# Attention beside a feed-forward layer on one core: a block's first step ordered anew on VectorE and ScalarE, and one product moved on TensorE

## The chip, the core and the metric

The kernel runs on 1 core of one Trainium2 chip. The metric is the device time of one execution in microseconds (us). The median of 3 runs stands for a kernel.

## The reference, cut to what matters

The input is 4096 tokens of 256 channels. Three layers follow each other, each behind a layer normalisation of x: half a feed-forward layer, attention in groups of 64 tokens with 16 heads of 16 channels, and half a feed-forward layer with the same weights.

```python
x = x + 0.5 * ffn(layernorm(x))
x = x + attention(layernorm(x))
x = x + 0.5 * ffn(layernorm(x))

def attention(x):                  # groups of 64 tokens
    q, k, v = split(x @ w_qkv)     # 256 channels each
    q, k = rmsnorm(q) * ln_w, rmsnorm(k) * ln_w
    att = softmax(causal(q @ k.T / 4))        # by head
    return (att @ v) @ w_proj

def ffn(x):                        # 8 routed experts, 2 of them for a token, and a shared one
    shared = silu(x @ sg) * (x @ su) @ sd
    routed = sum over the chosen experts of weight * (silu(x @ rg) * (x @ ru) @ rd)
    return shared + routed
```

## The kernel before, in words

Every matrix product is made of three: operands are split into a high part (a copy in the type fp32r, ScalarE) and a low part (the value less its high part, VectorE), and TensorE multiplies high by high, high by low and low by high.

A feed-forward layer is made of blocks of tokens and, in each, 8 chunks of 128 hidden channels. For one chunk TensorE makes `gate` and `up` (six matmuls of 512 columns each), ScalarE takes SiLU of the gate (`silu`), VectorE multiplies the two (`h_product`, tile h_s), ScalarE makes the high part (`h_high`, hh), VectorE the low part (`fused_low`, hl), and TensorE adds the chunk's `down` product to out_p. When a block's 8 chunks are done, VectorE adds out_p to x (`add_shared`).

The change lies in one stage, the fused one. There the attention of 32 tiles of 128 tokens is laid beside the second shared half of the first feed-forward layer (8 blocks) and the first shared half of the second (2 blocks). The stage has 40 steps, counted here from 0; each has two chunks, so a block has four steps, and steps 0, 4, 8 and so on are a block's **first steps** (`c == 0` in the code). In one step five tiles are in work, each at another stage of attention: tile normalisation (`stats` and `normal` on VectorE with a power on GpSimd between them, then `z_transpose`), q, k and v (`qkv`, tile quad; `qk_normal` and `values_low` on VectorE), scores (`scores`; `masked` and `highest` on VectorE, then a subtraction of the maximum on GpSimd and the exponential on ScalarE), values (`prob_transposes`, `values`) and the output (`y_transpose`, `project`, added to x on VectorE). From step 26 on the second layer's input is prepared as well: on TensorE as `prep` (transposes of zn, the **T** steps 29, 33 and 37; the router's product, the **R** steps 30, 34 and 38; a small product in steps 32 and 36), on VectorE as `others` (chains of small operations for step s - 1, called in step s), `banks` and others.

Each engine works through its own list in the order in which the code is written; semaphores alone tie the lists together. What sets the order of a step is `fused_step`, once for TensorE (line 576), once for ScalarE (line 773), once for VectorE (line 1205) and once for GpSimd (line 1398). A wait holds up all that stands behind it on its engine. Those that matter here:

- `scores` (line 553) overwrites quad, and waits until `values_low` (line 1144) has read v from it; `head_transposes` (line 527) waits for `qk_normal` (line 1151), which waits for a power on GpSimd (line 1406).
- `up` waits for `h_product` of the chunk before; `down` waits for `fused_low` of its chunk.
- `values` (lines 568 and 569) waits for `masked` (line 1165), `z_transpose` (line 494) for `normal` (line 1134), `y_transpose` (line 500) for the outputs on VectorE (line 1184), and `prob_transposes` (line 537) for the exponential (line 812), which waits for GpSimd's subtraction (line 1412), and that for `highest` (line 1171).
- the second part of `qkv` (v) waits until the output's addition to x (line 1227) has read quad.
- `prep` in a T or R step waits for `heads_low` (line 1159).

In VectorE's list of a step other than a block's first, `h_product` stands ahead of `qk_normal`, and `values_low` behind it; in a first step of the kernel before, `h_product` stands between `qk_normal` and `values_low`.

Of the kernel before, what the change touches and what calls it, by code (L numbers as in the profile page):

```python
# [28 lines left out]
def program(nc, x_in, w_qkv, ln_w, w_proj, router_w, rg, ru, rd, sg, su, sd, out):  # L29
# [12 lines left out]
    SB = 512  # L42
# [20 lines left out]
    with ExitStack() as ctx:  # L63
# [276 lines left out]
        def _(pe):  # L340
# [235 lines left out]
            def fused_step(s):  # L576
# [28 lines left out]
                if keys is not None:  # L605
                    scores(keys, z, out)
                if c == 0:
                    up(n + 1, b % 2, c + 1, buf, SB)
                if any(block_at(pf, step, pb, c) is not None for step in ("T", "R", "M")):
                    wait(pe, sm["a_pl"], probs + 1 if probs is not None else upto(s, -LAG["probs"]))  # L610
                    wait(pe, sm["a_qkl"], upto(s, 1 - LAG["z"]))
                    prep(pf, pb, c)
                if c:
                    up(n + 1, b % 2, c + 1, buf, SB)
                if probs is not None:
# [57 lines left out]
        def _(act):  # L673
# [99 lines left out]
            def fused_step(s):  # L773
# [14 lines left out]
                if z is not None:  # L788
# [6 lines left out]
                    values_high(z)  # L795
                h_high(n, SB)
                silu(n + 1, SB)
                if z is not None:
                    heads_high(z)
                prep(pf, pb, c)  # L800
                if 0 <= refill < NCH:
# [41 lines left out]
        def _(dve):  # L843
# [291 lines left out]

            def values_low(t):
                dve.wait_ge(sm["a_vh"], t + 1)
                q = t % VDEEP
                for g in range(2):
                    for r in range(2):  # L1140
                        src = quad[64 * g:64 * g + 64, 1, 0:C].rearrange("p (j r d) -> p j r d", r=2, d=HD)[:, :, r, :]
                        o = 32 * g + HD * r
                        rows = slice(64 * r, 64 * r + 64)
                        last = v.tensor_tensor(vv[rows, q, :, 1, o:o + HD], src, vv[rows, q, :, 0, o:o + HD], ALU.subtract)  # L1144
                last.then_inc(sm["a_vl"], 1)

# [58 lines left out]
            def fused_step(s):  # L1205
# [8 lines left out]
                if s == 0:  # L1214
                    half_low(0, NEB - 1, NCH - 1)
                others(s - 1, 0)
                prev = before(phase, b) if phase == "s1" or b else ("s1", NB - 1)
                if s == 0:
                    for j in range(ETILES[1]):
                        expert_row(0, NEB - 1, j)  # L1220
                elif c == 0:
                    add_shared(0 if prev[0] == "s1" else 1, *prev)
                if ahead is not None and c:
                    normal(ahead)
                if out is not None:
                    dve.wait_ge(sm["a_x"], out + 1)
                    v.tensor_tensor(xtile(out), quad[:, 1, C:2 * C], xtile(out), ALU.add).then_inc(sm["a_o"], 1)
                if probs is not None:
                    row_sums(probs)
                    inverse_sums(probs)  # L1230
# [3 lines left out]
                if z is not None:  # L1234
                    dve.wait_ge(sm["a_sq"], 2 * z + 2)
                    wait(dve, sm["a_qr"], z)
                    v.tensor_scalar(qke[:, :], ssq[:, :], 1.0 / C, RMS_EPS, ALU.mult, ALU.add).then_inc(sm["a_qke"], 1)
                if c:
                    h_product(n, SB)
                if z is not None:  # L1240
                    qk_normal(z)
                if not c:
                    h_product(n, SB)
                if z is not None:
                    values_low(z)
                others(s - 1, 1)
                fused_low(n)
                if z is not None:
# [3 lines left out]
                if ahead is not None and not c:  # L1252
                    stats(ahead)
                if keys is not None:
                    highest(keys)
                h_product(n + 1, SB)
                if ahead is not None and not c:
                    normal(ahead)
                banks(s)
# [483 lines left out]
```

## Time and profile before

| | |
|---|---|
| median of 3 runs (lowest, highest) | 2156.45 us (2149.70, 2159.97) |
| the profiled execution: its time, its span | 2151.81 us, 2150.1 us |
| mean granted TensorE clock over the span | 0.986 |
| TensorE matmuls busy | 2106.3 us, 98% |
| VectorE, ScalarE, GpSimd busy | 1387.1 us, 960.5 us, 425.5 us |
| fused stage, 686 to 1315 us: matmuls busy, VectorE busy | 598.77 us and 509.05 us of 629 us, clock 0.95 |

The profile is of one execution; the span runs from its first instruction to its last. In rows of the timeline the first number is the start in us, the second the length, then engine, line, operation and tiles; "x4" is the number of instructions merged, and brackets hold the engine's idle time just before and what ended it. Matmuls overlap each other, so that the length of one is more than the time from its start to the start of the next. The granted clock of TensorE (PEclk) is given as a share of 2.4 GHz; 0.50 is 1.2 GHz.

### The profile page before, as it was taken

The numbers are of one execution on the slowest core, as the hardware profiler recorded it, in microseconds if no ns is written. First come the engines' busy times: TensorE is split into PE (matmuls) and PEld (weight loads), VectorE is DVE, ScalarE is ACT, GpSimd is POOL, SyncE is SP. The second block draws the span as 40 slices with busy tenths as digits, with TensorE's granted clock in tenths as the row PEclk, the third lists the DMA queues.
The fourth block names the chain that finished last, engine by engine and source line by source line (L and its number), as shares of the span: only waits on it lengthen the run. The fifth ranks groups of instructions, "written<-read, shape, count | busy, mean of one in ns | idle before, by whom it ended". The sixth has DMA issues, their size and how long they took to land.

```text
span 2150.1 us, 37545 instructions
## 1 busy us (share of the span) xinstructions
PE 2106.3 (98%) x13844; PEld 1927.8 (90%) x13844; DVE 1387.1 (65%) x3108; ACT 960.5 (45%) x1910; POOL 425.5 (20%) x369
## 2 busy tenths in 40 slices
PE   8999999999999999999999999999999999999999
PEld 7888899999998788888887888888999999988888
DVE  7666556666664788888887876666466666633333
ACT  4233335555553555555555443333355555522222
POOL 3423211122112121111122323332112121200000
PEclk9999999999999999999998889999999999999999
DMA  9231225464445434444344432221244444441010
GB/s 275 93 116 58 74 63 142 127 156 98 104 107 159 117 95 109 113 118 102 95 107 119 118 80 91 79 90 49 70 104 106 110 102 105 112 134 59 30 60 20
DMA packets 295975, 218.69 MB, mean 102 GB/s; under 512 B 69241, under 2 KB 276525, under 8 KB 295792
## 3 DMA queue, kind: packets, MB, share of 16 engines
q1 hardware_dynamic: 278128, 194.92, 32.2%
q0 software_dynamic: 17664, 21.38, 5.6%
q8 instruction: 110, 1.80, 0.4%
q14 instruction: 73, 0.60, 0.1%
HBM read 129.48 MB, written 93.23 MB: 104 GB/s over the span
## 4 chain that ended last, share of the span: by engine, by line
PE 88%; DVE 7%; issue 2%; SPq 1%; ACT 1%; DMA 1%; POOL 1%; another core or an unknown queue 0%; DVEq 0%; ACTq 0%
PE gate_up_p L345 29%; PE quad L345 24%; PE out_p L383 22%; PE misc L383 4%; PE quad L553 2%; PE quad L568 2%; PE misc L537 1%; PE quad L569 1%; PE misc L409 1%; DVE h_s L1032 1%; PE misc L401 1%; DVE vv L1144 1%; PE misc L418 1%; PE misc L420 1%; DVE den_a L1194 1%
## 5 line engine op out<-in xcount | busy, mean ns | idle before, releaser
L345 PE MATMUL gate_up_p<-zh,w 128*128 128x512 f32 (+2 forms) x2368 | 710.2, 362 | 0.5 <-DVE zl L1322 0.5
L722 ACT CAST hh<-h_s 128x512 fp32r<-128x512 f32 (+2 forms) x511 | 276.0, 540 | 732.6 <-DVE h_s L1032 680.5
L345 PE MATMUL quad<-zh,w 128*128 128x512 f32 (+2 forms) x1728 | 481.9, 346 | 0.0
L345 PEld LDWEIGHTS gate_up_p<-zh,w 128*128 128x128 f32 x2368 | 433.4, 190 | 50.4 <-issue 2.0
L383 PE MATMUL out_p<-w,hh 128*128 128x256 f32 x2808 | 460.8, 283 | 4.6 <-DVE hl L1048 2.6
L383 PEld LDWEIGHTS out_p<-w,hh 128*128 128x128 f32 x2808 | 405.6, 190 | 27.8 <-DVE hl L1048 5.2
L345 PE MATMUL gate_up_p<-zl,w 128*128 128x512 f32 (+2 forms) x1184 | 425.3, 359 | 0.4 <-issue 0.4
L1048 DVE TENSOR_TENSOR hl<-h_s,hh 128x512 fp32r<-128x512 f32 (+2 forms) x431 | 247.2, 573 | 135.9 <-ACT hh L722 119.8
L1032 DVE TENSOR_TENSOR h_s<-gate_up_p,sg_s 128x512 f32<-128x512 f32 (+2 forms) x296 | 178.5, 603 | 237.0 <-PE gate_up_p L345 229.3
L345 PEld LDWEIGHTS quad<-zh,w 128*128 128x128 f32 x1728 | 308.5, 188 | 24.7
L345 PE MATMUL quad<-zl,w 128*128 128x512 f32 (+2 forms) x864 | 295.4, 342 | 0.0
L1032 DVE TENSOR_TENSOR h_s<-quad,sg_s 128x512 f32<-128x512 f32 (+2 forms) x215 | 122.9, 572 | 225.6 <-PE quad L345 163.4
L1459 POOL DMA_INDIRECT y_d<-eo,tmeta x80 | 129.0, 1613 | 615.5 <-DVE eo L931 600.8
L345 PEld LDWEIGHTS gate_up_p<-zl,w 128*128 128x128 f32 x1184 | 225.4, 190 | 20.2
L711 ACT ACTIVATE sg_s<-gate_up_p 128x512 f32<-128x512 f32 (+2 forms) x296 | 156.3, 528 | 165.3 <-PE gate_up_p L345 154.0
L383 PE MATMUL out_p<-w,hl 128*128 128x256 f32 x1404 | 226.4, 280 | 0.0
L383 PEld LDWEIGHTS out_p<-w,hl 128*128 128x128 f32 x1404 | 194.0, 191 | 0.0
L345 PEld LDWEIGHTS quad<-zl,w 128*128 128x128 f32 x864 | 162.7, 188 | 11.5
L711 ACT ACTIVATE sg_s<-quad 128x512 f32<-128x512 f32 (+2 forms) x216 | 108.5, 502 | 126.4 <-PE quad L345 99.9
L1436 POOL DMA_INDIRECT slots_d<-zn,slot_i x128 | 126.4, 988 | 181.5 <-DVE zn L1025 137.7
L705 ACT CAST w<-stage 128x384 fp32r<-128x384 f32 x256 | 131.1, 512 | 22.2 <-DMA stage<-in_L_ffn_rd 20.3
L954 DVE TENSOR_TENSOR w<-stage,w 128x384 fp32r<-128x384 f32 x256 | 140.4, 549 | 0.0
(187 smaller groups left out, 2516.5 us busy)
## 6 DMA issues: line engine op xcount, KB each, us to landing
stage<-in_L_ffn_rg SPq DMA_DIRECT2D x128, 128.0 KB
stage<-in_L_ffn_ru SPq DMA_DIRECT2D x128, 128.0 KB
stage<-in_L_ffn_rd SPq DMA_DIRECT2D x128, 128.0 KB
heads_d<-qkh SPq DMA_DIRECT2D x128, 128.0 KB
q_t<-heads_d SPq DMA_DIRECT2D x32, 384.0 KB, 4.6
k_t<-heads_d SPq DMA_DIRECT2D x64, 192.0 KB, 4.7
slots_d<-empty SPq DMA_DIRECT2D x16, 662.5 KB, 7.4
zh_d<-zh SPq DMA_DIRECT2D x16, 512.0 KB
```

Of the source, the lines that this page charges most:

```text
L345: last = pe.matmul(dst, a, b, start=(k == 0), stop=(k == 3 * n - 1))
L383: last = pe.matmul(out[:, j // 2, o:o + C], a[:, par, cols], w[:, hi, :], start=(c == 0 and i == 0 and j % 2 == 0), stop=(c == NCH - 1 and ...
L553: last = pe.matmul(quad[0:rows, j // 4, o:o + P].rearrange("p (r c) -> p r c", r=2), queries[:, at:at + rows], k_t[:, j, :, own], start=(g ...
L568: pe.matmul(quad[:, j // 4, o:o + P], ph[:, j, :], vv[:, q, j, :, :].rearrange("p a c -> p (a c)"), start=True, stop=False)
L705: nc.scalar.copy(W[buf_of(f, u)][:, 0, j, o:o + HALF_PIECE], stage[:, j % 2, o:o + HALF_PIECE]).then_inc(sm["wh_done" if o else "wh_half"], 1)
L711: nc.scalar.activation(sg_s[:, n % 2, 0:ncol], gate_p[bank_of(n)][:, 0:ncol], ACT.Silu).then_inc(sm["silu_done"], 1)
L722: nc.scalar.copy(hh[:, n % 2, 0:ncol], h_s[:, n % 2, 0:ncol]).then_inc(sm["hh_done"], 1)
L954: last = v.tensor_tensor(w[:, 1, j, cols], stage[:, j % 2, cols], w[:, 0, j, cols], ALU.subtract)
L1032: v.tensor_tensor(h_s[:, n % 2, 0:ncol], up_p[bank_of(n)][:, 0:ncol], sg_s[:, n % 2, 0:ncol], ALU.mult).then_inc(sm["h_done"], 1)
L1048: v.tensor_tensor(hl[:, n % 2, 0:ncol], h_s[:, n % 2, 0:ncol], hh[:, n % 2, 0:ncol], ALU.subtract).then_inc(sm["hl_done"], 1)
L1436: g.indirect_dma_start(out=slots_d[f], out_offset=bass.IndirectOffsetOnAxis(ap=slot_i[:, c, t:t + 1], axis=0), in_=zn[:, k % 2, j, :], in_ ...
L1459: g.indirect_dma_start(out=y_d[f], out_offset=bass.IndirectOffsetOnAxis(ap=tmeta[:, q, j:j + 1], axis=0), in_=eo[:, par, j, :], in_offset= ...
```

## The change

In a block's first step, VectorE does half of `values_low` ahead of `qk_normal` and half behind it, and `h_product` behind both; `fused_low` of the first chunk and the tile normalisation stand ahead of `highest`; ScalarE makes `h_high` behind `heads_high`. In every step from 1 on, `others(s - 1, 0)` stands behind the addition of the output to x. In the T and R steps TensorE makes the second chunk's `up` ahead of `prep`.

```diff
 # TensorE
-                if c == 0:
-                    up(n + 1, b % 2, c + 1, buf, SB)
+                up(n + 1, b % 2, c + 1, buf, SB)
                 if any(block_at(pf, step, pb, c) is not None for step in ("T", "R", "M")):
                     wait(pe, sm["a_pl"], probs + 1 if probs is not None else upto(s, -LAG["probs"]))
                     wait(pe, sm["a_qkl"], upto(s, 1 - LAG["z"]))
                     prep(pf, pb, c)
-                if c:
-                    up(n + 1, b % 2, c + 1, buf, SB)
                 if probs is not None:
                     values(probs, z, keys, out)
 # ScalarE
-                h_high(n, SB)
+                if c:
+                    h_high(n, SB)
                 silu(n + 1, SB)
                 if z is not None:
                     heads_high(z)
+                if not c:
+                    h_high(n, SB)
 # VectorE
-            def values_low(t):
+            def values_low(t, groups=(0, 1)):
                 dve.wait_ge(sm["a_vh"], t + 1)
                 q = t % VDEEP
-                for g in range(2):
+                for g in groups:
...
-                last.then_inc(sm["a_vl"], 1)
+                if groups[-1]:
+                    last.then_inc(sm["a_vl"], 1)
...
-                others(s - 1, 0)
...
                 if out is not None:
                     dve.wait_ge(sm["a_x"], out + 1)
                     v.tensor_tensor(xtile(out), quad[:, 1, C:2 * C], xtile(out), ALU.add).then_inc(sm["a_o"], 1)
+                if s:
+                    others(s - 1, 0)
...
+                if z is None or c:
+                    h_product(n, SB)
+                if z is not None and c:
+                    qk_normal(z)
+                    values_low(z)
+                elif z is not None:
+                    values_low(z, (0,))
+                    qk_normal(z)
+                    values_low(z, (1,))
+                    h_product(n, SB)
+                others(s - 1, 1)
                 if c:
-                    h_product(n, SB)
-                if z is not None:
-                    qk_normal(z)
-                if not c:
-                    h_product(n, SB)
-                if z is not None:
-                    values_low(z)
-                others(s - 1, 1)
-                fused_low(n)
+                    fused_low(n)
                 if z is not None:
                     heads_low(z)
                 if keys is not None:
                     masked(keys)
                 if ahead is not None and not c:
                     stats(ahead)
+                if not c:
+                    fused_low(n)
+                if ahead is not None and not c:
+                    normal(ahead)
                 if keys is not None:
                     highest(keys)
                 h_product(n + 1, SB)
-                if ahead is not None and not c:
-                    normal(ahead)
```

The three places in the lists of instructions follow. First VectorE in a first step, from the mean square of q and k (qke) to the outputs (y_s); qk is `qk_normal`, vv `values_low`, h_s `h_product`, hl `fused_low`, qkl `heads_low`, p_s `masked`, ast, amv and ave `stats`, smax `highest`, azn `normal`. Before:

```order
L1237 TENSOR_SCALAR qke<-ssq 128x2
L1151 SCALAR_TENSOR_TENSOR qk<-quad,qkr,lnw 128x256 x2
L1032 TENSOR_TENSOR h_s<-gate_up_p,sg_s 128x512
L1144 TENSOR_TENSOR vv<-quad,vv 64x8x16 x4
L1116 TENSOR_TENSOR hl<-h_s,hh 128x512
L1159 TENSOR_TENSOR qkl<-misc,qkh 128x512
L1165 TENSOR_TENSOR p_s<-quad,causal 128x1024
L1124 BN_STATS ast<-x 128x6
L1126 BN_AGGR amv<-ast 128x2
L1128 TENSOR_SCALAR ave<-amv 128x1
L1171 TENSOR_REDUCE smax<-p_s 128x16
L1032 TENSOR_TENSOR h_s<-gate_up_p,sg_s 128x512
```

The list goes on with the tile normalisation (azn). The same place with the change:

```order
L1144 TENSOR_TENSOR vv<-quad,vv 64x8x16 x2
L1152 SCALAR_TENSOR_TENSOR qk<-quad,qkr,lnw 128x256 x2
L1144 TENSOR_TENSOR vv<-quad,vv 64x8x16 x2
L1032 TENSOR_TENSOR h_s<-gate_up_p,sg_s 128x512
L1160 TENSOR_TENSOR qkl<-misc,qkh 128x512
L1166 TENSOR_TENSOR p_s<-quad,causal 128x1024
L1124 BN_STATS ast<-x 128x6
L1126 BN_AGGR amv<-ast 128x2
L1128 TENSOR_SCALAR ave<-amv 128x1
L1116 TENSOR_TENSOR hl<-h_s,hh 128x512
L1134 TENSOR_SCALAR azn<-x,amv,ard 128x256
L1172 TENSOR_REDUCE smax<-p_s 128x16
```

v's low parts now end ahead of h_s, and hl and azn stand ahead of the maximum.

Second, TensorE in step 29, a T step, from the last scores on; zn is what `prep` transposes, gate_up_p is `up`. Before:

```order
L553 MATMUL quad<-k_t,q_t 66x128
L401 MATMUL misc<-ident,zn 128x128 x8
L345 MATMUL gate_up_p<-zh,w 128x512
L345 MATMUL gate_up_p<-zl,w 128x512
L345 MATMUL gate_up_p<-zh,w 128x512 x2
L345 MATMUL gate_up_p<-zl,w 128x512
L345 MATMUL gate_up_p<-zh,w 128x512
L568 MATMUL quad<-vv,ph 128x128
```

With the change:

```order
L553 MATMUL quad<-k_t,q_t 66x128
L345 MATMUL gate_up_p<-zh,w 128x512
L345 MATMUL gate_up_p<-zl,w 128x512
L345 MATMUL gate_up_p<-zh,w 128x512 x2
L345 MATMUL gate_up_p<-zl,w 128x512
L345 MATMUL gate_up_p<-zh,w 128x512
L401 MATMUL misc<-ident,zn 128x128 x8
L568 MATMUL quad<-vv,ph 128x128
```

The transposes now stand between `up` and `values`.

Third, VectorE in step 27 with the change, where `others` has eleven operations (lines 861 to 882, the first five shown); x is the output's addition:

```order
L1128 TENSOR_SCALAR ave<-amv 128x1
L1134 TENSOR_SCALAR azn<-x,amv,ard 128x256
L1228 TENSOR_TENSOR x<-quad,x 128x256
L861 TENSOR_TENSOR lnd<-st 128x4
L862 TENSOR_TENSOR lnm<-st 128x4
L863 TENSOR_TENSOR lnv<-st 128x4
L865 TENSOR_TENSOR lndd<-lnd 128x4
L866 TENSOR_SCALAR mean<-lnm 128x4
```

The row sums (den_a) follow behind line 882. Before, lines 861 to 882 stood between ave and azn, and azn, x and den_a followed each other.

## Rows read from the trace of the kernel before

**Rows 1.** windows, seven stretches: length, busy us by engine, PEclk (third from the end)
```profile
715.28:718.70 3.42, 3.42 (x14) 2.93 (x13) 2.82 (x3) 0.54 (x1) 1.09 (x1) 0.50 0.48 160
...
1025.90:1036.14 10.24, 10.24 (x41) 9.38 (x40) 7.61 (x12) 1.97 (x4) 2.45 (x2) 0.50 0.56 140
1138.54:1152.19 13.65, 13.65 (x54) 12.53 (x54) 5.23 (x9) 2.67 (x4) 3.73 (x3) 0.50 0.58 132
...
1302.38:1305.79 3.41, 3.41 (x12) 2.83 (x12) 1.18 (x3) 0.00 (x0) 2.50 (x4) 0.50 0.30 103
sum 58.02, PE 58.02 PEld 52.46 DVE 31.22 ACT 9.29 POOL 14.31; mean PE 8.29 PEld 7.49 DVE 4.46 ACT 1.33 POOL 2.04
```

**Rows 2.** who waited, TensorE, 686 to 1315 us: total, times, longest
```profile
PE quad L553 <- DVE vv L1144: 9.6, 9, 1.1
```

**Rows 3.** timeline, step 12 up to its scores: start, length, engine, line
```profile
812.75 1.06 ACT L770 CAST vv<-quad 64x128 fp32r<-64x128 f32 x4
814.43 0.88 DVE L1151 SCALAR_TENSOR_TENSOR qk<-quad,qkr,lnw 128x256 f32<-128x256 f32 x2 [0.81 <-POOL qkr L1406]
815.82 1.19 DVE L1144 TENSOR_TENSOR vv<-quad,vv 64x128 fp32r<-64x128 f32 x4
817.15 1.57 PE L553 MATMUL quad<-k_t,q_t 96*128 96x128 f32 x16 [1.13 <-DVE vv L1144]
```

**Rows 4.** timeline, the same step after its scores
```profile
820.65 1.22 DVE L1171 TENSOR_REDUCE smax<-p_s 128x16 f32<-128x1024 f32 x1
820.80 0.55 POOL L1391 TENSOR_TENSOR ard<-ave,mhalf 128x1 f32<-128x1 f32 x1 [6.41 <-DVE ave L1128]
821.95 1.90 POOL L1412 TENSOR_TENSOR p_s<-p_s,smax 128x1024 f32<-128x1024 f32 x1 [0.59 <-DVE smax L1171]
822.38 1.62 DVE L1134 TENSOR_SCALAR azn<-x,amv,ard 128x256 f32<-128x256 f32 x1
824.05 0.44 PE L494 MATMUL misc<-ident,azn 128*128 128x128 f32 x2 [0.59 <-DVE azn L1134]
824.80 1.06 ACT L812 ACTIVATE p_s<-p_s 128x1024 f32<-128x1024 f32 x1
826.43 1.06 PE L537 MATMUL misc<-ident,p_s 128*128 128x128 f32 x8
```

**Rows 5.** line 1134, the tile normalisation: least, median, most ns
```profile
L1134 DVE TENSOR_SCALAR azn<-x,amv,ard x32: 405/414/1620, 689.8 to 1241.2; 128x256 f32<-128x256 f32 x32
```

**Rows 6.** timeline, a GpSimd power beside a low-part subtraction, then alone
```profile
56.17 0.69 DVE L1048 TENSOR_TENSOR hl<-h_s,hh 128x512 fp32r<-128x512 f32 x1 [0.69 <-ACT hh L722]
56.40 1.99 POOL L1421 TENSOR_TENSOR rstd<-vare,mhalf 128x8 f32<-128x8 f32 x1
85.96 1.67 POOL L1421 TENSOR_TENSOR rstd<-vare,mhalf 128x8 f32<-128x8 f32 x1 [5.83 <-DVE vare L882]
```

**Rows 7.** timeline, TensorE at preparation products, steps 29, 30 and 38
```profile
1118.55 1.06 PE L401 MATMUL misc<-ident,zn 128*128 128x128 f32 x8 [1.12 <-DVE qkl L1159]
1120.61 0.39 PE L345 MATMUL gate_up_p<-zh,w 128*128 128x512 f32 x1
1137.87 0.25 PE L418 MATMUL misc<-router,zh 128*128 128x16 f32 x1 [1.13 <-issue]
1300.41 0.28 PE L418 MATMUL misc<-router,zh 128*128 128x16 f32 x1 [0.21 <-DVE pl L1233]
```

**Rows 8.** timeline, step 27
```profile
1072.44 0.15 DVE L861 TENSOR_TENSOR lnd<-st 128x4 f32<-128x4 f32 x1
1072.60 0.55 POOL L1391 TENSOR_TENSOR ard<-ave,mhalf 128x1 f32<-128x1 f32 x1 [3.77 <-DVE ave L1128]
1074.68 1.21 DVE L1194 TENSOR_REDUCE den_a<-p_s 128x16 f32<-128x1024 f32 x1
1078.94 1.19 DVE L1144 TENSOR_TENSOR vv<-quad,vv 64x128 fp32r<-64x128 f32 x4
1080.27 1.57 PE L553 MATMUL quad<-k_t,q_t 96*128 96x128 f32 x16
```

More of the change, by code:

```diff
@@ L1227, in fused_step @@
                     v.tensor_tensor(xtile(out), quad[:, 1, C:2 * C], xtile(out), ALU.add).then_inc(sm["a_o"], 1)
+                if s:
+                    others(s - 1, 0)
                 if probs is not None:
```

## The prediction

> **What bounds the kernel now.** I read the page's busy times first: TensorE is at work for 98% of the span, so that only its stalls and its clock can give time back. Then the windows by clock: seven stretches, all in the fused stage, 58.02 us together, ran at 0.50 of the clock, 1.2 GHz instead of 2.4 [rows 1]. TensorE was busy all through them, so each cost about half its length, 29.0 us in all. Then TensorE's waits in the fused stage: the largest group by far is the scores waiting for v's low parts, 9.6 us in 9 waits [rows 2], eight of which are the eight first steps that have a tile in this place, of 1.13 or 1.14 us each. Last the timeline of one first step and of three preparation steps.
>
> The reader should put the last two views side by side. The scores of step 12 stood 1.13 us because VectorE did the first chunk's h_product between the q/k normalisation and v's low parts [rows 3]. In steps 29, 33, 30 and 34 TensorE stood 1.12 or 1.13 us in front of a preparation product, behind a low part of q and k [rows 7]. Of the seven stretches at 1.2 GHz, three began within 2 us of such a stall of the scores (steps 8, 24 and 36: 3.41, 10.24 and 10.24 us), two during the router's product behind such a stall (steps 30 and 34, 13.65 us each), one behind the router's product of step 38, which had stood only 0.21 us (3.41 us), and one behind a wait for a DMA (3.42 us) [rows 1, 7]. No step without one of these lost the clock.
>
> **First steps, up to the scores.** Nothing is added or taken away: VectorE, ScalarE and TensorE have the same instructions before and after, and GpSimd's and the DMA queues' lists stay as they are. VectorE sits idle 0.81 us in front of the normalisation, for a GpSimd power [rows 3]. ScalarE has v's high parts at 812.75 + 1.06 = 813.81. Half of the four low parts, 1.19 / 2 = 0.60 us, then runs to 814.43, just when the power lands: this half is free. The normalisation keeps its time, 814.43 + 0.88, about 815.33, and the other half ends at 815.93, where it ended at 817.01 before. The scores start 0.14 us behind it as before, at 816.07 for 817.15: **1.08 us** earlier. The h_product moves from 815.2 to 815.9; what waits for it is the second up, which cannot start before the scores' 1.4 us are over, so the move costs nothing, and ScalarE's high part, which now stands behind SiLU and the heads' copy, that is, behind work that is earlier than before. If that cover were gone the second up would stand up to 0.7 us.
>
> **First steps, behind the scores.** The mask, the values and the down product come 1.08 us earlier with the scores. The tile normalisation took 1.62 us beside GpSimd's subtraction and held up TensorE 0.59 us [rows 4], where its median is 0.41 us [rows 5]. In its new place, ahead of the maximum, the subtraction has not begun, so the 0.59 us go. But the maximum now waits for it, and behind the maximum stand the subtraction, the exponential and TensorE's transposes of the probabilities. GpSimd's power follows the statistics, at 819.72 instead of 820.80; it takes 0.55 us, but now the low part hl runs on VectorE at the same time. Elsewhere a power that began beside such a subtraction took 1.99 us where it takes 1.67 alone, 0.32 us more [rows 6]. So: power done at 820.6, normalisation 0.41 to 821.05, maximum 1.22 to 822.3, subtraction 1.90 to 824.3, exponential 1.06 to 825.4, transposes at 825.5 instead of 826.43 [rows 4]. A first step gives **0.9 us**; TensorE could have come 1.08 + 0.59 = 1.67 us earlier, so a new stall of some 0.7 us, shared with the transposes of y, takes the rest. The bounds are 0.5, if y's multiplication is held by the subtraction too, and 1.67. Six such steps have no moved preparation: 5.4 us. In steps 32 and 36 the moved chain (below) eats most of it: 0.4 us for both.
>
> The Trainium skill, "SBUF — State Buffer", section "Who interferes with whom", has a rule that speaks against this place: the port pair that VectorE and GpSimd share is an exclusive lock, and the one that comes later waits for the whole instruction of the other. By it the power would wait for the end of hl, about 0.5 us and not 0.32, and the sum below would be 1.2 us smaller. The trace agrees that the two get in each other's way (0.32 us); the sum goes by the row.
>
> **Up ahead of the preparation products.** From the end of the T step's transposes (1119.61) to the end of the last up matmul (1121.00) are 1.4 us [rows 7], more than the 1.12 or 1.13 us of the stall, so up covers it whole, and nothing that up waits for is late. Preparation then ends 0.3 us later on TensorE, and the values come 1.1 us earlier. Of this I count 0.8 in step 29, where the exponential and a weight's copy on ScalarE come next, and 1.1 in step 30: 1.9 us. Steps 37 and 38 stood 0.97 and 0.21 us: 0.7 with a loss for the moved chain.
>
> **The moved chain.** Before, the small preparation operations of step 27 ran while VectorE would have waited for the tile's power; now the normalisation waits for it bare (1072.60 + 0.55 = 1073.15), then takes 0.41 us and the addition to x about as much, and only then comes the chain, some 1.5 us: it began at 1072.44 and was over 0.8 us ahead of the row sums, which had these two before them. The row sums start at 1075.5 for 1074.68 [rows 8]. All behind them is 0.85 us later. v's low parts ended at 1080.13 and the scores started at 1080.27: there were 0.1 us to spare. TensorE's waits for the addition to x go, but TensorE only arrives earlier at scores that are 0.85 us later. Steps 27, 31 and 35 lose **0.85 us each**, 2.6 us. In steps 33 and 34 the chain is a little shorter, 0.7, and comes off the 1.12 of the moved up: 0.85 gained in both. Sum of the direct terms: 5.4 + 0.4 + 1.9 + 0.7 + 0.85 - 2.6 = **6.7 us**, with bounds 2 and 13.
>
> **The clock.** Six of the seven stretches, 58.02 - 3.42 = 54.6 us, followed a stall that the change takes away or a router's product. At 2.4 GHz they would be 27.3 us shorter. I don't count on all of it. The router's product stays, and step 38 shows a fall behind it with hardly a stall [rows 7]. I take half a chance for each of the three R steps, at the mean of the three stretches there (10.24 us, so 5.1 lost): 7.7 us stay. Steps 27, 31 and 35 get new stalls of 0.5 to 0.8 us around the scores, less than those that were followed by a fall: a quarter each at 5.1: 3.8. That leaves 27.3 - 11.5 = **15.8 us**. Bounds: 0 and 27.3.
>
> **Sum.** 6.7 + 15.8 = 22.5; 2151.81 - 22.5 = 2129.3. The median of the runs lies 4.6 us over the profiled execution and the three runs 10.3 us apart, which is the size of two stretches at 1.2 GHz more or less; I forecast 2130.
>
> **Rivals.** (a) The clock falls as often as before, at other places: then only the direct 6.7 us are left, 2145 from the profiled time, 2149 from the median. For it: of the twelve stalls of 1.12 us or more in first, T and R steps seven were followed by no fall, so the link is loose, and the router's product stays. Against it: no stretch lies in a step that has neither. 0.20. (b) VectorE bounds the whole preparation: in all of steps 27 and 31 to 36 the chain is 0.85 us late and nothing of the moved up is seen there; 0.85 in 33 and 34 and the 0.4 turn into losses of 0.85 in each of four steps, 4.7 us worse: 2134 to 2137. For it: 0.1 us to spare [rows 8]; against it: the T and R stalls are 1.1 us [rows 7]. 0.08. (c) Slower: the new stall of 0.7 us in front of the probabilities' transposes, with y's transposes beside it, is followed by a fall of the clock in each of the eight first steps. At 5.1 us each that is 41 us, while the scores' stretches (23.9 us, 11.9 lost) and the direct 6.7 go: 2151.8 + 41 - 18.6 = 2174. It decides from the point where that stall reaches the 1.1 us of those that were followed by a fall; against it, the 0.57 to 0.59 us that stood there in four first steps [rows 4] were never followed by one. 0.04. The forecast has 0.68.
>
> **How the numbers follow.** Low end: direct 13 and clock 25 off, 2114. High end: case (a) between its two values, 2147. A measurement of this kernel tells about 0.5%, 10.8 us. Faster by more than that is nearly all of the forecast (0.65 of 0.68), (b) (0.07) and, with luck in the direct terms, some of (a) (0.07): 0.79. The same: 0.17. Slower: 0.04.
>
> **What would show it.** In the new profile the wait of the scores for v's low parts should be gone from first steps (under 0.2 us each), the tile normalisation should have no 1.62 us in it, the T and R stalls should be under 0.3 us, and a new stall of 0.4 to 0.9 us should stand in front of the transposes of y or the probabilities. Step 27's scores should wait for v's low parts by 0.5 us or more. The stretches at 0.50 should come to some 20 to 30 us. I am wrong if they are still near 55 us, or if first steps are not shorter by 0.5 us or more.

## The result and the profile after

The changed kernel takes **2138.31 us** (median of five runs, 2134.61 to 2141.90) against 2156.45 us (five runs, 2149.70 to 2159.97, the three given above among them): ratio 0.9923, 95% interval 0.9898 to 0.9947, 18.1 us faster. On a second chip it was 2137.39 against 2153.11 us, 0.9935 (0.9914 to 0.9957). The profiled run took 2141.90 us with a span of 2140.2.

First the clock: the windows of the changed kernel at 1.2 GHz, those that answer to [rows 1] (length, busy us of TensorE, its weight loads, VectorE, ScalarE and GpSimd; granted clock; DMA share; GB/s), with the sum of all eight.

```profile
1076.06:1079.47 3.41, 3.41 (x14) 2.83 (x14) 2.70 (x3) 0.58 (x2) 0.00 (x0) 0.50 0.46 144
...
1171.64:1175.05 3.41, 3.41 (x14) 2.83 (x12) 2.91 (x6) 2.14 (x3) 1.37 (x2) 0.50 0.43 133
1216.01:1222.84 6.83, 6.83 (x30) 6.44 (x30) 3.17 (x7) 1.95 (x3) 1.60 (x1) 0.50 0.43 109
...
1287.69:1297.93 10.24, 10.24 (x47) 10.04 (x46) 3.92 (x8) 0.62 (x1) 5.34 (x6) 0.50 0.24 84
...
sum 37.53, PE 37.37 PEld 33.73 DVE 22.41 ACT 8.69 POOL 9.21; mean PE 4.67 PEld 4.22 DVE 2.80 ACT 1.09 POOL 1.15
```

They come to 37.53 us, where before had 58.02 [rows 1]; no first step has one any more but step 32. This profile is the slowest of the five runs. A measure for all runs is the span times one minus the mean granted clock, which is half of the time at 1.2 GHz and so the most that the clock can have cost, called the lost clock below: 12.4 us on average over the five runs of the changed kernel, 25.9 to 27.6 us for the kernel before on four other chips.

Then what TensorE waited for in the fused stage (total, times, longest).

```profile
PE misc L527 <- DVE qk L1152: 5.5, 9, 1.2
PE quad L500 <- DVE y_s L1185: 5.4, 8, 0.8
PE quad L553 <- DVE vv L1144: 3.2, 6, 0.5
PE gate_up_p L345 <- DVE h_s L1032: 2.3, 2, 2.0
```

The scores' wait of 9.6 us in 9 places [rows 2] is down to 3.2 in 6, none of them in a first step. In its place stand waits for the q/k normalisation, for y and for h_product. So the profile shows two things at once: the first steps are better, the preparation steps worse. Step 12 in the timeline, for [rows 3, 4]:

```profile
815.86 0.58 DVE L1144 TENSOR_TENSOR vv<-quad,vv 64x128 fp32r<-64x128 f32 x2 [0.24 <-ACT vv L767]
816.46 0.88 DVE L1152 SCALAR_TENSOR_TENSOR qk<-quad,qkr,lnw 128x256 f32<-128x256 f32 x2
817.36 0.60 DVE L1144 TENSOR_TENSOR vv<-quad,vv 64x128 fp32r<-64x128 f32 x2
818.11 1.58 PE L553 MATMUL quad<-k_t,q_t 96*128 96x128 f32 x16
821.60 0.68 DVE L1116 TENSOR_TENSOR hl<-h_s,hh 128x512 fp32r<-128x512 f32 x1
821.76 0.93 POOL L1399 TENSOR_TENSOR ard<-ave,mhalf 128x1 f32<-128x1 f32 x1 [5.37 <-DVE ave L1128]
822.73 0.41 DVE L1134 TENSOR_SCALAR azn<-x,amv,ard 128x256 f32<-128x256 f32 x1 [0.45 <-POOL ard L1399]
823.06 1.21 DVE L1172 TENSOR_REDUCE smax<-p_s 128x16 f32<-128x1024 f32 x1
826.27 0.43 DVE L1185 TENSOR_TENSOR y_s<-y_s,rden 128x256 f32<-128x256 f32 x1
826.75 0.44 PE L500 MATMUL quad<-ident,y_s 128*128 128x128 f32 x2 [0.71 <-DVE y_s L1185]
827.40 1.09 PE L537 MATMUL misc<-ident,p_s 128*128 128x128 f32 x8 [0.21 <-ACT p_s L812]
```

The scores wait for nothing. The normalisation takes 0.41 us where it took 1.62; but the power beside hl takes 0.93 us instead of 0.55 [rows 4], and TensorE stands 0.71 us in front of y's transposes and 0.21 in front of the probabilities'.

Step 27, for [rows 8]: the normalisation, the addition to x, the first and last operation of the moved chain, the row sums, and TensorE behind them.

```profile
1067.20 0.42 DVE L1134 TENSOR_SCALAR azn<-x,amv,ard 128x256 f32<-128x256 f32 x1 [0.66 <-POOL ard L1399]
1067.53 0.42 DVE L1228 TENSOR_TENSOR x<-quad,x 128x256 f32<-128x256 f32 x1
1067.86 0.16 DVE L861 TENSOR_TENSOR lnd<-st 128x4 f32<-128x4 f32 x1
...
1069.36 0.17 DVE L882 TENSOR_SCALAR vare<-msq 128x4 f32<-128x4 f32 x1
1069.44 1.22 DVE L1195 TENSOR_REDUCE den_a<-p_s 128x16 f32<-128x1024 f32 x1
...
1073.86 0.66 PE L527 MATMUL misc<-ident,qk 128*128 128x128 f32 x4 [0.71 <-DVE qk L1152]
1075.05 1.94 PE L553 MATMUL quad<-k_t,q_t 96*128 96x128 f32 x16 [0.54 <-DVE vv L1144]
```

VectorE stands 0.66 us for the power, and the chain of 1.6 us comes only behind it. TensorE stands 0.71 + 0.54 us, and 1 us later the clock falls. In step 38 VectorE stood even longer in front of the addition, with the chain behind it:

```profile
1281.77 0.42 DVE L1228 TENSOR_TENSOR x<-quad,x 128x256 f32<-128x256 f32 x1 [2.57 <-PE quad L345]
1282.11 0.16 DVE L1018 TENSOR_SCALAR den<-wexp 128x4 f32<-128x4 f32 x1
...
1283.22 1.21 DVE L1195 TENSOR_REDUCE den_a<-p_s 128x16 f32<-128x1024 f32 x1
...
1285.71 0.68 DVE L1032 TENSOR_TENSOR h_s<-gate_up_p,sg_s 128x512 f32<-128x512 f32 x1
...
1286.44 0.51 PE L345 MATMUL gate_up_p<-zh,w 128*128 128x512 f32 x1 [1.96 <-DVE h_s L1032]
```

The chain could have run in these 2.57 us. It made the row sums and h_product late, TensorE stood 1.96 us (0.81 us in this place in the kernel without the moved chain, A and B below), and the longest stretch at 1.2 GHz follows at 1287.69.

### The profile page after: what moved, and what is told of

It is laid out like the page before. It is cut to its first block, busy times and chain, and to the rows that moved or that the text cites. A ratio compares the mean times of both kernels' runs of the same rounds, so it can differ in the third digit from the quotient of the medians.

```text
span 2140.2 us, 37542 instructions
## 1 busy us (share of the span) xinstructions
PE 2097.8 (98%) x13844; PEld 1918.3 (90%) x13844; DVE 1381.3 (65%) x3108; ACT 960.4 (45%) x1910; POOL 428.0 (20%) x369
## 4 chain that ended last, share of the span: by engine, by line
PE 86%; DVE 7%; issue 2%; POOL 1%; ACT 1%; DMA 1%; SPq 1%; another core or an unknown queue 0%; DVEq 0%; ACTq 0%; POOLq 0%
PE gate_up_p L345 28%; PE quad L345 24%; PE out_p L383 21%; PE misc L383 4%; PE quad L553 2%; PE quad L568 1%; PE misc L537 1%; PE misc L409 1%; PE quad L569 1%; DVE p_s L1166 1%; PE misc L420 1%; PE misc L418 1%; DVE h_s L1032 1%; PE misc L401 1%; POOL p_s L1420 1%
## 5 line engine op out<-in xcount | busy, mean ns | idle before, releaser
L345 PEld LDWEIGHTS quad<-zl,w 128*128 128x128 f32 x864 | 162.7, 188 | 11.4
```

Source lines behind the costliest of these rows:

```text
L345: last = pe.matmul(dst, a, b, start=(k == 0), stop=(k == 3 * n - 1))
```

## The experiments

The change has three parts: the order of first steps (A), the up product ahead of the preparation products (B) and the preparation chain behind the addition to x (C). Chips differ a little, so each ratio is to the kernel before on the same chip; "lost" is the measure above, for the runs of that kernel.

| kernel | median us | ratio (95%) | mean clock | lost us |
|---|---|---|---|---|
| before, four chips | 2146.5 to 2153.1 | 1 | 0.987 to 0.988 | 25.9 to 27.6 |
| A alone | 2133.5 | 0.9931 (0.9907 to 0.9956) | 0.9949 | 11.0 |
| B alone | 2130.5 | 0.9925 (0.9898 to 0.9951) | 0.9935 | 13.9 |
| C alone | 2152.1 | 1.0008 (0.9989 to 1.0028) | 0.9892 | 23.3 |
| A and B | 2121.9 | 0.9883 (0.9853 to 0.9913) | 0.9970 | 6.4 |
| A and B, again | 2127.5 | 0.9892 (0.9867 to 0.9917) | 0.9960 | 8.5 |
| A, B and C (the change), again | 2137.4 | 0.9935 (0.9914 to 0.9957) | 0.9942 | 12.5 |
| A and B, statistics first | 2125.2 | 0.9866 (0.9843 to 0.9889) | 0.9952 | 10.2 |
| the same, again | 2123.0 | 0.9861 (0.9834 to 0.9888) | 0.9946 | 11.4 |
| before, filled | 2139.9 | 0.9940 (0.9918 to 0.9962) | 0.9949 | 11.0 |
| before, filled in first steps | 2144.7 | 0.9965 (0.9948 to 0.9983) | 0.9924 | 16.3 |
| before, filled in preparation steps | 2148.0 | 0.9984 (0.9966 to 1.0003) | 0.9897 | 22.2 |
| the same, long ahead of the router | 2140.9 | 0.9968 (0.9949 to 0.9988) | 0.9939 | 13.0 |

**The parts.** The up product, from the kernel before:

```
-                if c == 0:
-                    up(n + 1, b % 2, c + 1, buf, SB)
+                up(n + 1, b % 2, c + 1, buf, SB)
                 if any(...):
...
                     prep(pf, pb, c)
-                if c:
-                    up(n + 1, b % 2, c + 1, buf, SB)
```

The chain, from the kernel before (in VectorE's fused step):

```
-                others(s - 1, 0)
...
                 if s == 0:
+                    others(s - 1, 0)
...
                     v.tensor_tensor(xtile(out), quad[:, 1, C:2 * C], xtile(out), ALU.add).then_inc(sm["a_o"], 1)
+                if s:
+                    others(s - 1, 0)
```

A alone is the changed kernel with both of these taken back; A and B is the changed kernel with the second taken back. What was expected of A, of B, of C and of A and B, in this order:

> Only the first-step order on VectorE and ScalarE; up and the moved chain stay as they were before the change. Theory 1 (each freed stall is worth its own length, and the clock falls that stood behind it go with it): eight first steps give 1.1 us each (8.8), steps 0 and 4 lose 1.5 us together, and the clock of steps 8, 24 and 36 comes back (some 7.5 us); the falls in steps 30, 34 and 38 stay. 2156.5 - 14.8, so about 2142 us (2137 to 2147), with no wait of the scores for v's low parts in a first step. Theory 2 (the first steps' gain is lost again before the end of the stage, what decides is the clock in the preparation steps): 2150 us or more.

> Only the up product ahead of the preparation products. Theory 1 (the router's product loses the clock because of the 1.1 us stall in front of it): steps 30 and 34 keep 2.4 GHz, worth 6.8 us each, and 3.6 us of stalls go: 2156.5 - 17, about 2140 us. Theory 2 (the router's product loses the clock by itself): only the stalls go, 2153 us, and the stretches at 1.2 GHz still begin in steps 30 and 34.

> Only the preparation chain moved behind the addition to x. Theory 1 (the chain makes VectorE late for the row sums and all behind them): steps 27, 31, 33, 35, 36 and 37 are 0.4 to 0.7 us longer each, and a clock fall or two may be added: 2156.5 + 3 to 8, about 2161 us. Theory 2 (the move is harmless, since VectorE waits there for the q/k power anyway): 2156 us. Theory 3 (the addition to x, now earlier, helps TensorE): TensorE's 2.4 us of waits for x go, 2154 us.

> The changed kernel with the preparation chain back ahead of the addition to x, so the first-step order and the up product alone. Theory 1 (the chain costs): steps 27, 31, 33, 35, 36 and 37 give back 0.4 to 0.7 us each, and the stretches at 1.2 GHz in steps 27, 31 and 35 (1.7 us lost in each) go: 2138.3 - 8, about 2130 us (2125 to 2134). Theory 2 (harmless): 2138 us. Theory 3 (the chain's move is part of the gain): over 2141 us.

Between the medians, A gave 14.4 us (Theory 1: 14.8), B 17.3 (Theory 1: 17) and C lost 4.3; as a ratio C's loss is 1.7 us, with an interval from 2.4 gained to 6 lost, which leaves only Theory 3 unlikely. A and B without C gave 25.9 us, 0.9883 of before where the change had 0.9923 and 0.9935 (Theory 1). The stretches that A left are those expected, in steps 30, 34 and 38, and one each in steps 6 and 33. In B's profile, though, steps 30 and 34 each still have one, as Theory 2 said, of 3.41 us where before had 13.65:

```profile
1136.36:1139.77 3.41, 3.41 (x16) 3.12 (x15) 2.70 (x5) 1.12 (x2) 1.82 (x2) 0.50 0.35 83
1214.87:1218.28 3.41, 3.41 (x14) 3.09 (x13) 2.26 (x5) 1.33 (x2) 0.00 (x0) 0.50 0.18 62
```

They begin 2.2 and 2.4 us behind the router's last product, and TensorE had no stall over 0.1 us in the 5 us before them. So B's time is that of Theory 1, and its mechanism is shown in part only.

TensorE's waits show what C does. C alone:

```profile
PE quad L553 <- DVE vv L1144: 12.3, 14, 1.1
PE misc L527 <- DVE qk L1151: 5.5, 9, 1.2
```

A and B, where the two are almost gone:

```profile
PE quad L500 <- DVE y_s L1185: 6.1, 9, 1.2
...
PE misc L527 <- DVE qk L1152: 1.1, 4, 0.3
...
PE quad L553 <- DVE vv L1144: 0.5, 1, 0.5
```

In step 27 of that kernel the chain runs while the power does, and the normalisation waits for nothing:

```profile
1065.82 0.15 DVE L861 TENSOR_TENSOR lnd<-st 128x4 f32<-128x4 f32 x1
...
1067.40 0.41 DVE L1134 TENSOR_SCALAR azn<-x,amv,ard 128x256 f32<-128x256 f32 x1
1067.73 0.42 DVE L1228 TENSOR_TENSOR x<-quad,x 128x256 f32<-128x256 f32 x1
1068.06 1.21 DVE L1195 TENSOR_REDUCE den_a<-p_s 128x16 f32<-128x1024 f32 x1
```

Step lengths, worked out from the timeline as the distance between the first SiLUs of two steps, tell the rest; a star is the second profile of the changed kernel (or, in the last two columns, of that kernel) where the clock fell in the first.

| step | before | A, B, C | A, B | A, B, statistics first |
|---|---|---|---|---|
| 0 | 7.59 | 8.46 | 8.52 | 7.59 |
| 4 | 8.59 | 9.23 | 9.23 | 8.37 |
| 12 | 18.90 | 17.75 | 17.75 | 17.15 |
| 27 | 17.51 | 18.26* | 17.49 | 17.51 |
| 31 | 18.96 | 20.01* | 19.34 | 18.96 |
| 32 | 20.87 | 21.46* | 20.59 | 20.08 |
| 35 | 18.51 | 19.26* | 18.43 | 18.49* |
| 37 | 15.32 | 16.04 | 15.20 | 15.11 |

C costs 0.7 to 0.9 us in each of the steps 27, 31, 32, 35 and 37 in company of A and B, and alone as much (step 27 18.25 us, step 35 19.23, step 37 16.19); there some clock came back (23.3 us lost for 25.9), by chance as far as the runs tell.

**The clock.** A frees stalls and B frees stalls, so their gain in clock could come from work that is earlier or from TensorE no longer standing. The next kernels separate the two: the kernel before gets products whose results nobody reads, in the place of the stall.

```
+            def fill(n, count):
+                wait(pe, sm["h_done"], bank_before(n) + 1)
+                for _ in range(count):
+                    pe.matmul(up_p[bank_of(n)][:, :], ones[:, :], hh[:, 1, :], start=True, stop=True)
...
+                if s >= 8 and c == 0:
+                    fill(n + 1, 4)
                 if keys is not None:
                     scores(keys, z, out)
...
+                if s in (29, 30, 33, 34, 37):
+                    fill(n + 1, 4)
                 if any(...):
```

> The kernel before the change, with four products of 512 columns (their results are overwritten by the second up product) put into TensorE's list right ahead of the scores of the first steps 8 to 36 and of the preparation products of steps 29, 30, 33, 34 and 37, where it otherwise stands 1.0 to 1.1 us. Nothing comes earlier by this; TensorE works 0.9 us of the wait instead of standing. Theory 1 (the falls to 1.2 GHz come from TensorE standing there): the falls of steps 8, 24, 30, 34 and 36 go, and the time lies 15 us or more under before, 2131 us or less where before has 2147. Theory 2 (they come from the kind of work in these steps, the router's product above all): the falls stay, the time is that of before within 4 us.

> The kernel before the change with the four filling products in the first steps 8 to 36 only. Nothing comes earlier. Theory 1 (each fall belongs to the standing right ahead of it): the falls of steps 8, 24 and 36 go, worth about 8 us, those of steps 30 and 34 stay: 0.996 of before, mean clock from 0.988 to 0.992. Theory 2 (what TensorE did in the steps ahead counts for the falls in steps 30 and 34 too, since the first-step order alone got 15 of 26 us back): 0.993 of before or less.

> The kernel before the change with the four filling products in steps 29, 30, 33, 34 and 37 only. Theory 1 (the standing ahead of the router's product takes the clock there): the falls of steps 30 and 34 go, worth up to 13 us, those of steps 8, 24 and 36 stay: 0.994 of before. Theory 2 (the router's product takes the clock by itself, as the fall left in step 34 of the filled kernel suggests): under 5 us, 0.998 of before.

Step 12 of the filled kernel, TensorE:

```profile
816.38 1.20 PE L579 MATMUL gate_up_p<-hh,ones 128*128 128x512 f32 x4
817.58 1.57 PE L553 MATMUL quad<-k_t,q_t 96*128 96x128 f32 x16
```

The four products stand where the stall of 1.13 us was, and the step is as long as before (18.89 us for 18.90). Yet the kernel is 13 us faster, 2 less than expected, and of the falls named only that of step 34 stayed: Theory 1 but for that step. Filled in first steps alone it is 7.5 us faster, and no first step has a fall in the profile: Theory 1 (0.996 expected, 0.9965 measured). That is as much as A has beyond what its steps gave: in A's own profile six first steps are 1.15 us shorter, step 36 1.2 (16.72 for 17.92 in the filled kernel, where the clock held), step 32 0.3, steps 0 and 4 longer by 1.6, in all 6.8 of its 14.4 us; 7.6 remain. The kept profiles, one execution of each run, agree: first steps whose scores stood 1.13 or 1.14 us had a stretch at 1.2 GHz in 13 of 40 cases (five profiles), those without this stall in 1 of 72 (nine profiles; the one is step 32 of the changed kernel, behind a wait of 1.20 us for the q/k normalisation). In preparation steps alone the filling gave 3.4 us, nearer to Theory 2 (0.998; measured 0.9984, an interval that reaches 1). The windows of the filled kernel, and the first of the router's products there, show why:

```profile
1217.38:1227.62 10.24, 10.24 (x41) 9.37 (x40) 3.76 (x8) 1.95 (x3) 1.90 (x1) 0.50 0.59 127
```

```profile
1215.14 0.25 PE L418 MATMUL misc<-router,zh 128*128 128x16 f32 x1 [0.16 <-issue]
```

That is step 34. The router's product had begun at 1215.14 after a stall of 0.16 us, and the clock fell all the same, 0.3 us behind the last of these products. (With preparation steps alone filled it fell so in step 30, and step 34 kept the clock.) But B, which puts the six products of up there instead of four, lost 13.9 us of clock, not 22.2. So a further kernel filled twelve products ahead of the router's:

```
-                if s in (29, 30, 33, 34, 37):
-                    fill(n + 1, 4)
+                if s in (29, 30, 33, 34, 37, 38):
+                    fill(n + 1, 12 if s in (30, 34, 38) else 4)
```

> As the kernel with filling products in the preparation steps alone, but with twelve products of 512 columns (2.8 us, as many as the up product has columns) ahead of the router's product of steps 30, 34 and 38, so that each of these steps is 1.7 to 2.8 us longer, 6 us in all. Theory 1 (the up product ahead of the router gave more clock than four products because TensorE's array works longer right ahead of the narrow products): mean clock 0.993 as with up alone, where four products gave 0.990, and a time of about 2147. Theory 2 (it is something else, such as what follows the router's product): mean clock 0.990 and a time of about 2154.

(Its comparison with up is wrong in one point: up has six such products, 1.4 us [rows 7], so twelve are twice as many.) Mean clock 0.9939 in twelve runs, where four products gave 0.9897 in twelve: Theory 1. Steps 30 and 34 were 21.70 and 21.42 us long without a fall, where the kernel before had 26.32 and 26.38 with one; against four products (20.29 and 20.00 in profiles where the clock held) they are 1.4 us longer each. So work that is thrown away, and lengthens two steps by 1.4 us, leaves the kernel 0.3% faster than before (0.9949 to 0.9988). That the kernel loses less clock with more wide products ahead of the router is shown by these means. Why is not: twelve also leave TensorE no stall there, where four leave 0.16 us, and up changes what follows the router as well. A stall is not needed for a fall, since with up ahead there is none either and B's profile has the two stretches above. Counted over all fourteen profiles, steps 30 and 34 had a stretch in 8 of 8 cases behind a stall of 1.13 or 1.14 us, in 2 of 4 with four products, in 5 of 14 with up ahead and in none of 2 with twelve. TensorE in step 30:

```profile
1135.28 2.96 PE L579 MATMUL gate_up_p<-hh,ones 128*128 128x512 f32 x12
```

**What is left in first steps.** The stall for y, the power beside hl, and steps 0 and 4. From A and B:

```
-                if c:
+                if c or z is None:
                     h_high(n, SB)
...
-                if not c:
+                if not c and z is not None:
                     h_high(n, SB)
...
+                if ahead is not None and not c:
+                    stats(ahead)
                 if keys is not None:
                     masked(keys)
-                if ahead is not None and not c:
-                    stats(ahead)
-                if not c:
+                if z is None and not c:
                     fused_low(n)
                 if ahead is not None and not c:
                     normal(ahead)
+                if z is not None and not c:
+                    fused_low(n)
```

> The changed kernel itself, beside the others of this call on one chip. Before gave 2147.8 us on the chip of the last call, 8.6 less than on the first chip. Theory 1 (moving the preparation chain costs, alone and in company): 2130 us, 8 over the 2121.9 of the order without it. Theory 2 (it costs no more than the 1.7 us it showed alone): 2124 us.

> The order without the moved chain, and in first steps the tile statistics ahead of the mask and the tile normalisation ahead of the low part hl; in steps 0 and 4, which have no tile for v, ScalarE's high part ahead of the second SiLU as before the change. Theory 1 (in first steps the power beside hl and the late y are what is left): the power takes 0.55 us again instead of 0.93, the maximum ends 0.6 us earlier, the stall ahead of y's transposes falls from 0.7 to 0.2 us or less, and steps 0 and 4 give back 1.5 us: 2121.9 - 5.5, about 2116 us. Theory 2 (the mask, now 0.3 to 0.5 us later, passes its delay on): steps 0 and 4 alone, 2120 us. Rival on the clock: with fewer stalls nothing more is gained there, since only 6 us are left.

> The order without the moved chain once more, on one chip with the next: 0.988 of before, as in its first runs.

> The first-step order with the statistics ahead of the mask, without the moved chain. Steps 0 and 4 were 1.7 us and eight first steps 0.6 us each shorter in the profile (6.5 us). Theory 1 (that holds): 0.985 of before, 6 us under the kernel above. Theory 2 (the clock takes it back, as in its first runs, where the mean clock was 0.995 against 0.997): the same as the kernel above within 3 us.

Step 12 of this kernel:

```profile
818.50 1.23 DVE L1166 TENSOR_TENSOR p_s<-quad,causal 128x1024 f32<-128x1024 f32 x1
818.65 0.55 POOL L1399 TENSOR_TENSOR ard<-ave,mhalf 128x1 f32<-128x1 f32 x1 [3.81 <-DVE ave L1128]
819.64 0.40 DVE L1134 TENSOR_SCALAR azn<-x,amv,ard 128x256 f32<-128x256 f32 x1
819.96 0.69 DVE L1116 TENSOR_TENSOR hl<-h_s,hh 128x512 fp32r<-128x512 f32 x1
820.56 1.21 DVE L1172 TENSOR_REDUCE smax<-p_s 128x16 f32<-128x1024 f32 x1
823.77 0.42 DVE L1185 TENSOR_TENSOR y_s<-y_s,rden 128x256 f32<-128x256 f32 x1
```

The power beside the mask takes its 0.55 us, the normalisation finds it done, and TensorE's stall for y is gone, while the values now wait 0.21 us for the mask; a first step takes 17.15 us for 17.75, steps 0 and 4 are back. On the chip where this ran beside the change itself it took 2125.19 us (2120.49 to 2126.90) against 2137.39 (2136.20 to 2143.74); beside A and B 2122.99 (2118.39 to 2124.12) against 2127.54 (2125.89 to 2132.65). As ratios the theories of the first run were 0.985 and 0.987, and 0.9866 does not tell them apart. In the second the steps promised 6.5 us and 4.6 came: between the two theories, since the clock lost more (11.4 us for 8.5). Both profiles of this kernel have a stretch of 6.83 us in step 30, 0.8 and 0.6 us behind the router's last product, with up's six products right ahead of the router and no stall of TensorE over 0.1 us in the 5 us before. In the second:

```profile
1130.20:1137.03 6.83, 6.83 (x30) 6.53 (x30) 3.24 (x7) 2.01 (x4) 3.48 (x2) 0.50 0.62 136
```

So wide products ahead make the fall rarer, and do not end it.

The change once more, 16 us under before, misses both numbers expected of it, which were set for a faster chip; as ratios they were 0.992 and 0.989, and 0.9935 is beyond Theory 1: C costs some 10 us in company, at most 4 to 6 of it in clock (12.5 us lost for 6.4 and 8.5) and the rest in steps: those of the table, and step 38, 17.17 us in the second profile of the change for 15.37 without C, each with one stretch of 3.41 us. The order with the statistics first is the fastest kernel here, 0.986 of before.

## Why the prediction held, and where its steps did not

The forecast was 2130 us, 22.5 us under the profiled execution; measured were 2138.3, 18.1 us under the median of before, inside the range. It held by its clock term; of the direct terms little came (below), and the wide range took the difference up. The rivals: (a), no gain in clock, falls with the lost clock of 12.4 us for some 26; (b), VectorE in the preparation as the bound, is in part what C made: its 2134 to 2137 lies nearer to 2138.3 than the forecast, and its losses came in steps 27, 31, 32, 33, 35 and 37, but up's gain was seen in step 29; (c), a fall in each first step, did not come. Of the signs only the stretches are off, 37.5 us in this profile for 20 to 30; over the five runs they were 25 us on average (twice the lost clock).

- **First steps.** Forecast 0.9 us each, measured 1.15 (17.75 for 18.90). The mechanism is as told: half of the low parts hidden behind the power, scores without a wait and 1.07 us earlier (1.08 forecast; 6.94 us behind the step's first SiLU for 8.01), a new stall of 0.71 + 0.21 us. The transposes of the probabilities come 16.23 us after the step's first SiLU (827.40 - 811.17) where they came 17.29 after it (826.43 - 809.14): 1.06 us earlier for the 0.9 forecast.
- **Power beside hl.** Forecast 0.32 us, measured 0.38 (0.93 for 0.55). The Trainium skill, "SBUF — State Buffer", section "Who interferes with whom", would have the power wait for hl's end at 822.28 and end at 822.83 (an estimate with the 0.55 us of [rows 4]); it ended at 822.69. The measured delay lies between the row of before and the rule, nearer to the row. But the row itself is not a fixed price: there the same sum gives 56.17 + 0.69 + 1.67 = 58.53, and the power ended at 58.39 [rows 6]. Both ended 0.14 us ahead of the rule, so that the delay goes with how much of hl is left when the power starts, 0.46 us there and 0.52 here.
- **ScalarE's high part behind the second SiLU.** The step that failed is "what waits for it ... behind work that is earlier than before". In steps 0 and 4 there is no tile for v, and nothing is earlier. There the high part came behind the second SiLU and the down product waited, 0.64 us in step 0; these two steps lost 0.87 + 0.64 = 1.5 us, which no term held. With the high part back ahead of the second SiLU there, in the kernel with the statistics first, steps 0 and 4 took 7.59 and 8.37 us again.

```profile
658.29 0.71 PE L383 MATMUL out_p<-w,hh 128*128 128x256 f32 x4 [0.64 <-DVE hl L1116]
```

- **Up ahead of preparation.** In step 29 the stall of 1.12 us is gone and the step 0.96 us shorter (18.07 for 19.03; 0.8 forecast). In the other steps C hides it; with B alone step 33 is 1.10 us shorter (18.10 for 19.20) and step 37 0.45 (14.87 for 15.32).
- **The moved chain.** Steps 27, 31 and 35 lost 0.75, 1.05 and 0.75 us (2.6 forecast, 2.55 measured). The step that failed is that the others lose little: in 32 the change lost 0.6 us and in 36 it gained 0.1 at most (17.83 and 18.01 us for the 17.92 of the filled kernel), where 0.4 was to be gained in both; step 37 lost 0.7, and step 33, where the scores still waited 0.54 us, lost 0.5, where 0.85 was to be gained in 33 and 34. I had reckoned the chain's length against the stall that up frees, and not seen that VectorE first stands for the projection (2.57 us in step 38) and that h_product, far behind the chain, then holds the next up. So the direct terms are about 1 us and not 6.7: 6.9 from six first steps and 0.96 from step 29, some 1 us from steps 30 and 34 (only roughly, since before lost the clock there), less 1.5 for steps 0 and 4, 2.55, 0.6, 0.7 and 0.5 for the others, and 2 for steps 38 and 39 (27.1 us together in the second profile of the change for 25.1 before, each with one stretch of 3.41 us). That is under the lower bound of 2.
- **The clock.** Forecast 15.8 us. The lost clock fell from some 26 to 12.4 us, so that the clock gave some 14 at most; on the second chip the ratio gives 14.0 us, and less the 1 of the steps that leaves 13. The size was about right. The cause was right for first steps: filling their stalls gave 7.5 us with nothing earlier. For the R steps it was half right: filling the stall with four products gave little, twelve gave more (lost clock 13.0 us for 22.2), and with up ahead the clock still fell in 5 of 14 cases without a stall. So the stall alone is not the cause there; that how much TensorE does ahead of the router counts is likely, and not shown apart from the rest.

What stays open: why first steps 8, 24 and 36 lost the clock before and 12, 16 and 20, with the same stall, did not; the place of falls differs between profiles of one kernel, so that single falls are read as chance here and only means are used. What would give back the 10 us of clock that the fastest kernel still loses was not tried.

## What to carry to other kernels

Where TensorE is the bound, a stall of one microsecond can cost more through its clock than through its length: read the stretches at 1.2 GHz beside the waits, and judge them by the mean over many runs. Wide products right ahead of narrow ones that lose the clock made the falls rarer here, and did not end them: try it, and judge it by the mean clock. Moving small operations behind a wait is free only if nothing was waiting there to be filled: look at what an in-order engine did during the wait before, for that is the work that now comes late.

## What the runs showed of the hardware

- Products whose results are thrown away made the kernel 0.6% faster (0.9940, 0.9918 to 0.9962), with the steps no shorter: mean granted clock 0.9949 for 0.9877.
- First steps in which TensorE stood 1.13 or 1.14 us ahead of the scores lost the clock in 13 of 40 cases, the others in 1 of 72.
- In steps 30 and 34 TensorE lost the clock in or behind the router's products in 8 of 8 cases behind a stall of 1.13 or 1.14 us, in 2 of 4 with only 0.16 us of standing, in 5 of 14 with the six products of up right ahead of the router and no standing, and in none of 2 with twelve products of 512 columns (2.96 us) ahead.
- A GpSimd power on one column took 0.55 us with VectorE idle (at 828.03 us before), beside the maximum, which reads one operand from SBUF, and beside the mask, which reads one from PSUM and one from SBUF. Beside hl, which reads two from SBUF, it took 0.93 us in each of seven first steps and ended 0.41 us behind hl's end.
